# The last edge pass of a graph network on one core: edge rows loaded turned, indices staged by ten batches, and another order of VectorE's work

**Profile.** How to read it: one execution, slowest core, us unless ns; L and a number is a source line. 1 busy time by engine, 2 the same in 40 slices (tenths; PEclk the granted TensorE clock), 3 DMA queues, 4 the chain that set the end, 5 groups by cost and what they waited for, 6 DMA issues and landing times. The chain is left out here.

```text
span 6241.4 us, 131196 instructions
## 1 busy us (share of the span) xinstructions
PE 4684.1 (75%) x34493; PEld 3765.7 (60%) x34494; DVE 3888.5 (62%) x12908; ACT 2901.7 (46%) x6046; POOL 3083.4 (49%) x3290
## 2 busy tenths in 40 slices
PE   0003777777772787777739999999998599999997
PEld 0002677777762777777725665445444488888886
DVE  8884666666657776777777777100000588888887
ACT  4001444444441444444426666000000499999997
POOL 3660777777764677777700000000000178888885
PEclk9998999999995899999969999999999799999998
DMA  1001222222242122222202333556555244444444
GB/s 36 1 2 44 53 54 54 54 54 54 54 44 52 44 53 53 53 53 53 53 5 114 143 143 152 203 191 207 199 191 171 80 143 140 139 139 140 138 138 118
DMA packets 347635, 594.93 MB, mean 95 GB/s; under 512 B 76767, under 2 KB 222128, under 8 KB 347216
## 3 DMA queue, kind: packets, MB, share of 16 engines
q1 hardware_dynamic: 237024, 348.44, 16.5%
q0 software_dynamic: 110192, 242.20, 16.0%
HBM read 483.72 MB, written 107.48 MB: 95 GB/s over the span
## 5 line engine op out<-in xcount | busy, mean ns | idle before, releaser
L1317 POOL DMA_INDIRECT rings<-tab,stage_idx x1840 | 1787.9, 972 | 583.2 <-issue 559.3
L1288 POOL DMA_INDIRECT rings<-tab,stage_idx x880 | 912.7, 1037 | 238.5 <-issue 199.8
L1278 POOL COPY stage_idx<-dst_idx 128x4 int32 (+1 forms) x220 | 87.8, 399 | 1793.9 <-POOLq L2188 1792.6
L1616 ACT ACTIVATE slab_b<-a_x 128x512 f32<-128x512 f32 x460 | 274.7, 597 | 1356.5 <-PE a_x L1584 1342.3
L1582 PE MATMUL a_x<-quarter,rings 128*128 128x128 f32 x3680 | 858.5, 317 | 0.0
L1523 DVE SCALAR_TENSOR_TENSOR slab_acc<-slab_acc,slab_b,a_o 128x129 f32 x1840 | 637.9, 347 | 346.9 <-PE a_o L1602 263.2
L1581 PE MATMUL a_x<-far_bf,slab_b 128*128 128x128 bf16 x1840 | 417.3, 227 | 546.8 <-DVE slab_b L1509 287.7
L1584 PE MATMUL a_x<-own,quarter 128*128 x3680 | 754.1, 289 | 0.0
L1892 PE MATMUL bs_a<-rings,slab_h 128*128 128x512 bf16 (+1 forms) x1911 | 701.5, 369 | 12.5 <-DMA rings<-adjacency 12.5
L1892 PE MATMUL bs_a<-rings,slab_b 128*128 128x512 bf16 (+1 forms) x1911 | 701.9, 369 | 0.0
L1892 PE MATMUL bs_a<-rings,slab_a 128*128 128x512 bf16 (+1 forms) x1911 | 701.7, 369 | 0.0
(11 more groups left out here) (426 smaller groups left out, 9740.8 us busy)
## 6 DMA issues: line engine op xcount, KB each, us to landing
rings<-adjacency SPq DMA_DIRECT2D x338, 512.0 KB
adjacency<-rings SPq DMA_DIRECT2D x169, 512.0 KB, 2.6
rings<-in_edge SPq DMA_DIRECT2D x880, 64.0 KB
rings<-tab,stage_idx POOLq DMA_INDIRECT x2720
tab<-rings SPq DMA_DIRECT2D x52, 131.0 KB, 2.2
tab<-rings SPq DMA_DIRECT2D x26, 256.0 KB, 2.1
grouped<-slab_acc POOLq DMA_INDIRECT x245, 2.1
out<-slab_x SPq DMA_DIRECT2D x1, 3072.0 KB
```

What stands on the lines that cost most here:

```text
L1288: pool.indirect_dma_start(out=place[:, before, k, :], out_offset=None, in_=table, in_offset=bass.IndirectOffsetOnAxis(ap=stage[:, before, ...
L1317: pool.indirect_dma_start(out=place[:, r, k, :], out_offset=None, in_=table, in_offset=bass.IndirectOffsetOnAxis(ap=stage_idx[:, half * AR ...
```

**Timings so far.**

- median of 3 runs: 6248.3 us (6248.07 to 6255.58)
- profiled execution: 6244.44 us, span 6241.4 us
- busy in the span: TensorE 4684.1 us (75%), VectorE 3888.5 (62%), ScalarE 2901.7 (46%), GpSimd 3083.4 (49%)
- mean granted TensorE clock: 0.94 of full speed

**Reference program.**

```python
src, dst = edge_index
z = jnp.concatenate([x[dst], x[src], edge_attr], axis=-1)   # 3 x 128 numbers an edge
gate = jax.nn.sigmoid(z @ W_f + b_f)
core = jax.nn.softplus(z @ W_s + b_s)
msg = gate * core
agg = jax.ops.segment_sum(msg, dst, num_segments=x.shape[0])
return x + agg
```

**Patch.**

- An input `edge_t`, the edge attributes turned (128 x 106250), is added. SyncE loads [features x 128 edges] pieces of it, 512 bytes a partition, straight as the matmul's operand; TensorE's transposes of edge rows and ScalarE's copies of them go. SyncE waits for `projected` in place of `joined`.
- For edges out of order (not this input) `sort_edges` first builds a sorted, turned table; on this input its body is skipped behind a test on each engine.
- GpSimd uses `feed` with a ring of four slots: it copies forty index columns once in ten batches, where `gathers` copied four a batch.
- The turned one-hots use both `tp` banks in turn, so TensorE waits for the copy of two batches ago.
- TensorE no longer waits for the gathered rows; VectorE does, ahead of its addition to `zp`.
- VectorE's four node additions stand one by one between its other operations; `split` is signalled behind the gate's half alone, `cored` behind the core's.
- ScalarE widens the one-hots to float32 at the end of its step, told by `widened`.

```diff
...
         grouped = dram("grouped", [SLOTS + P * GROUPS, GROUP], I32)
         adjacency = dram("adjacency", [GRPS * ITEMS // KEEP, P, KEEP * SPAN * P], BF16)
         pairs = dram("pairs", [ROWS + 1, 2 * P], I32)
+        sorted_edge_t = dram("sorted_edge_t", [D, TILES * P])
         tab0 = dram("tab0", [NB * P, W_ATT])
         tab1 = dram("tab1", [NB * P, W_ATT])
         tab2 = [dram(f"tab2_{n}", [NB * P, D]) for n in range(3)]
...
             steps(pool, BATCHES, ring, 1, step, head=2)
-        def feed(pool, tag, table, order, place, got, freed):
+        def feed(pool, tag, table, order, place, got, freed, ring=ARING):
...
                     turn = first + half
                     pool.wait_ge(staged, turn + 1)
                     for r in range(ARING):
-                        if not (opening and half == 0):
-                            pool.wait_ge(freed, (turn - 1) * ARING + r + 1)
+                        slot = (half * ARING + r) % ring
+                        if not (opening and half * ARING + r < ring):
+                            pool.wait_ge(freed, turn * ARING + r - ring + 1)
                         hold_wait(pool, passed)
                         if r == ARING - 1 and not (closing and half == TURNS - 1):
                             fetch(1 - half, turn + 1)
                         for k in range(U):
                             pool.indirect_dma_start(
-                                out=place[:, r, k, :], out_offset=None, in_=table,
+                                out=place[:, slot, k, :], out_offset=None, in_=table,
                                 in_offset=bass.IndirectOffsetOnAxis(
                                     ap=stage_idx[:, half * ARING + r, k:k + 1], axis=0)
-                            ).then_inc(got[r], 16)
+                            ).then_inc(got[slot], 16)
             pairs_of_turns = order["count"] // (ARING * TURNS)
             fetch(0, 0)
...
                     ordered_only(sp, body)
-        def gated(tag, table, edge_rows, own_gate, own_core, sums):
+        def sort_edges(tag, edge_rows, table_t):
+            turned, copied = sem(f"{tag}_turned"), sem(f"{tag}_copied")
+            stored = [sem(f"{tag}_stored{r}") for r in range(2)]
+            ring = rows[:, 0:RING * U * D].rearrange("p (r k f) -> p r k f", r=RING, k=U)
+            out_t = [rows2[:, r * U * P:(r + 1) * U * P] for r in range(2)]
+            with ExitStack() as local, nc.Block() as block:
...
+        def gated(tag, table, edge_t, sorted_t, own_gate, own_core, sums):
             hot_ready, turned, copied, joined = (sem(f"{tag}_{n}") for n in ("hot", "turned", "copied", "joined"))
             projected = sem(f"{tag}_projected")
             logged, split, gate_ready, sent = (sem(f"{tag}_{n}") for n in ("logged", "split", "gate", "sent"))
             mixed, merged, cleared, chain = (sem(f"{tag}_{n}") for n in ("mixed", "merged", "cleared", "chain"))
+            widened, cored = sem(f"{tag}_widened"), sem(f"{tag}_cored")
             ring = rows[:, :].rearrange("p (r k f) -> p r k f", r=RING, k=U)
             ering = rows2[:, :].rearrange("p (r k f) -> p r k f", r=RING, k=U)
             home = slab_h
...
             hot = [tiles4(a[:, 0:512]) for a in spare + [by_dst["noloop"]]]
             hot_t = [tiles4(work(512)) for _ in range(2)]
-            edge_t = [tiles4(work(512)) for _ in range(2)]
             soft = [tiles4(work(1024)) for _ in range(2)]
             both = [tiles4(work(1024)) for _ in range(2)]
             gate = [a[:, :, 0:D] for a in soft]
...
                 @block.gpsimd
                 def _(pool):
-                    from_table = (table, by_dst["idx"], stage_idx, ring, got)
-                    from_edges = (edge_rows, by_dst["edge"], stage_edge, ering, edge_got)
-                    ordered = is_in_order(pool)
-                    with pool.If(ordered == 0):
-                        gathers(pool, tag, [from_table, from_edges], joined)
-                    with pool.Else():
-                        gathers(pool, tag + "o", [from_table], joined)
+                    feed(pool, tag, table, by_dst, ring, got, joined, RING)
                 @block.sync
                 def _(sp):
                     def step(s, r):
                         if past(s, RING):
-                            sp.wait_ge(joined, s - (RING - 1))
+                            sp.wait_ge(projected, s - (RING - 1))
                         first = nc.values_load_multi_w_load_instructions(
                             by_dst["edge"][0:1, bass.ds(s * U, U)], engines=[sp.engine], min_val=0, max_val=E - P,
                             skip_runtime_bounds_check_because="the first edges are clamped to E - P")[1]
                         for k in range(U):
-                            sp.dma_start(ering[:, r, k, :], edge_rows[bass.ds(first[k], P), :]
+                            sp.dma_start(ering[:, r, k, :], edge_t[:, bass.ds(first[k], P)]
+                                         ).then_inc(edge_got[r], 16)
+                    def sorted_step(s, r):
+                        if past(s, RING):
+                            sp.wait_ge(projected, s - (RING - 1))
+                        for k in range(U):
+                            sp.dma_start(ering[:, r, k, :], sorted_t[:, bass.ds(s * (U * P) + k * P, P)]
                                          ).then_inc(edge_got[r], 16)
                     ordered = is_in_order(sp)
                     with sp.If(ordered == 1):
                         steps(sp, BATCHES, RING, 0, step)
+                    with sp.Else():
+                        steps(sp, BATCHES, RING, 0, sorted_step)
...
                                 dve.wait_ge(merged, (s - 5) * U + k)
                                 dve.tensor_tensor(acc, acc, op[1 - r][:, k, :], ALU.add).then_inc(merged, 1)
-                        if past(s, 4) and within(s, BATCHES + 4):
+                        later = past(s, 4) and within(s, BATCHES + 4)
+                        if later:
                             q = s - 4
                             dve.wait_ge(logged, q + 1)
                             dve.scalar_tensor_tensor(gate[r], both[r][:, :, 0:D], 0.0, soft[r][:, :, 0:D],
-                                                     ALU.min, ALU.subtract)
-                            dve.scalar_tensor_tensor(core[r], both[r][:, :, D:2 * D], 0.0, soft[r][:, :, D:2 * D],
-                                                     ALU.max, ALU.add).then_inc(split, 1)
+                                                     ALU.min, ALU.subtract).then_inc(split, 1)
                         if past(s, 5):
                             dve.wait_ge(mixed, s - 4)
                         merge(0)
-                        merge(1, 2)
-                        if past(s, 4) and within(s, BATCHES + 4):
+                        if later:
+                            dve.scalar_tensor_tensor(core[r], both[r][:, :, D:2 * D], 0.0, soft[r][:, :, D:2 * D],
+                                                     ALU.max, ALU.add).then_inc(cored, 1)
+                        merge(1)
+                        if within(s, BATCHES):
+                            if past(s, 2):
+                                dve.wait_ge(widened, s - 1)
+                                dve.wait_ge(turned, s - 1)
+                            dve.tensor_tensor(hot_bf[r], lanes(lane_bf), numbers(s), ALU.is_equal
+                                              ).then_inc(hot_ready, 1)
+                        merge(2)
+                        if later:
                             dve.wait_ge(gate_ready, q + 1)
-                            dve.wait_ge(split, q + 1)
+                            dve.wait_ge(cored, q + 1)
                             dve.tensor_tensor(core[r], core[r], gate[r], ALU.mult).then_inc(sent, 1)
                         merge(3)
-                        if within(s, BATCHES):
-                            if past(s, 2):
-                                dve.wait_ge(copied, s - 1)
-                            dve.tensor_tensor(hot_bf[r], lanes(lane_bf), numbers(s), ALU.is_equal
-                                              ).then_inc(hot_ready, 1)
                         if past(s, 2) and within(s, BATCHES + 2):
                             dve.wait_ge(projected, s - 1)
+                            arrived(dve, got, s - 2, (r4 - 2) % RING, 16 * U)
                             dve.tensor_tensor(both[r], zp[r][:], ring[:, (r4 - 2) % RING, :, :], ALU.add
                                               ).then_inc(joined, 1)
...
                         r = r4 % 2
                         if within(s, BATCHES):
                             pe.wait_ge(hot_ready, s + 1)
-                            arrived(pe, got, s, r4, 16 * U)
-                            arrived(pe, edge_got, s, r4, 16 * U)
-                            if past(s, 1):
-                                pe.wait_ge(copied, s)
+                            if past(s, 2):
```

(66 more changed lines are left out.)

**After the run.** The kernel needs nearly the same time, 0.25% less.

The changed kernel takes 6234.24 us (median of 8 runs, 6231.07 to 6244.03) against 6250.72 us for the kernel before, timed beside it. The ratio is 0.9975, with an interval of 0.9964 to 0.9986: 16.5 us less, a third of what was forecast and outside the range. The profiled execution's span is 6231.8 us.

The account below looks back on a forecast made before the run. GpSimd was taken to bound the last edge pass at 5.63 us a batch; the smaller index copy saves 45 us, shorter gathers up to 55 more, likeliest 55 less about 5 for the block: 6198 us, between 6160 and 6225.

Parts of the forecast that it names:

- GpSimd bounds the pass: Last edge pass: GpSimd's gathers, gaps and index copy take 5.63 us a batch, 1239 us, never standing still for another engine.
- The copy's price: GpSimd, last edge pass: index copy shrinks from 0.40 to about 0.04 us a batch; with gaps counted, 45 us less.
- the extra gaps: GpSimd, last edge pass: gathers behind a wait keep a fixed gap, so about 0.15 to 0.2 us a batch comes back.
- A gather costs 1037 ns or less after the change: GpSimd, last edge pass: gathers of 1037 ns make a batch 4 x (1.037 + 0.31) + 0.04 = 5.43 us.
- some of the excess over 972 ns would go: GpSimd's gathers, last edge pass: attention passes' gathers take 972 ns; up to 55 us more can be won.
- VectorE more densely busy holding up GpSimd more: Last edge pass: VectorE, more densely busy, may hold up GpSimd more, against the gather gain; no size given.
- Slower loads of the turned edge rows: Last edge pass: 512-byte strided reads could bring edge loads late, ending near 6300 us; chance of slower overall 0.03.
- The new block's own cost: One more block with its test and barrier: about 5 us, taken off the saving.

**Why the prediction missed its range.**

**GpSimd bounds the pass: right.** Before, its gathers, gaps and copies filled the whole pass (912.7 + 238.5 + 87.8 = 1239 us for 220 batches, 5.63 us each), with no wait over 0.3 us in its middle. It was still full after the change (1235.5 us). TensorE, ScalarE and VectorE lost 56, 100 and 40 us of busy time in a stretch of 1260 us, and the pass gained almost nothing from it.

**The copy's price: right.** Staging forty indices once in ten batches cut the copies from 87.8 to 7.6 us, and the extra gaps took 27.4 us back, where 33 to 44 us were forecast. With the staging put alone into the kernel before, the time fell from 6238.62 to 6197.01 us, 41.6 us; the forecast for this part was 45 us. What the copy cost was itself in part a hold by VectorE: 0.40 us on average, but 129 of the 220 took under 0.25 us, and of the 91 others 80 began inside an operation of VectorE with two operands in SBUF.

**A gather costs 1037 ns or less after the change: wrong, and this is the step that failed.** The forecast kept that duration, and hoped that some of the excess over 972 ns would go. It named the opposite, VectorE more densely busy holding up GpSimd more, and gave it no microseconds. More densely busy is not what it was, either: in the kernel with VectorE's operations in their old order VectorE was busy for 88% of the middle of the pass and the gathers took 983 ns, in the changed kernel for 79% and they took 1093 ns. What counts is where in VectorE's operations the gathers start. The gathers rose to 1093 ns: 49.3 us over 880 of them, on the engine that bounds. That ate the copy's gain: GpSimd's sum fell by 80.2 - 27.4 - 49.3 = 3.5 us.

**The main cause is VectorE's new order.** With VectorE's operations back in their old order and all else of the change kept, the gathers took 983 ns and the kernel 6127.74 us against 6238.62 us before, a saving of 110.9 us in place of 16.5 us. The 880 gathers fell from 962.0 to 864.7 us, by 97.3 us, and the two ratios, 0.9824 and 0.9975, lie 94 us apart. So the order the change brought costs about 94 us, and the rest of the change is worth about 111 us.

**How the order does it.** Four VectorE operations in a batch read both operands from SBUF. A gather that starts inside one of them is held until it ends: it took 1.35 us when it started 0.1 to 0.2 us into one, 1.28 at 0.2 to 0.3, 1.17 at 0.3 to 0.4, and the free 0.95 us when it started outside, even where such an operation began during the gather. Of 880 gathers, 214 started 0.05 to 0.4 us into one before the change, 360 after it, and 32 with the old order put back. With these four operations reading one operand from PSUM, of the same length and in the new order, 243 started there, all gathers took 949 ns on average and the kernel 6095.18 us: the hold comes from where the operands lie. The change set the four 0.80 us apart by placing node additions between them, and a held gather with its gap often takes 1.60 us, so one held gather can follow another; 151 of the 365 over 1100 ns were followed by one. In the old order VectorE's pattern repeats in 5.1 us and so do four gathers, nearly all at phases where little or nothing holds them.

The Trainium skill, "SBUF — State Buffer", section "Who interferes with whom", names this pair: a VectorE instruction with two SBUF inputs against a GpSimd instruction that reads SBUF. The run with PSUM operands agrees (949 ns, against 1093 with both operands in SBUF).

**What was bought for it.** Taking VectorE's waits between additions off (127.2 us before, 0.7 us after) won nothing: in their place stand 236.7 us of waiting for gathered rows and for TensorE. GpSimd had not been waiting for VectorE's results: in the middle of the pass no gap before a gather was over 0.3 us. With the old order put back VectorE has no slack (88% busy, the rest waits between additions), so at 5.1 us a batch it and GpSimd bound the pass together.

**Slower loads of the turned edge rows: not seen.** This was the forecast's way to a slower kernel. No wait of the pass names an edge load, the DMA share rose from 0.47 to 0.51, and with VectorE's old order all transfers together ran at 153 GB/s, in a pass about 100 us shorter, with no wait for an edge load either.

**A gain the sum had left out.** From the last gather's start to the end took 48.4 us before (6193.0 of 6241.4) and 37.7 us after (6194.1 of 6231.8). Before, the last batches' turning and projecting stood behind their gathers; now only the addition to `zp` does. All five other kernels in which VectorE waits for the gathers end 37 to 38 us after their last one, and the kernel with the staging alone 48.5 us after it. These 10.7 us are the largest part of the 16.5 us that the change brought; from the first gather's start to the last one's it won 4.7 us (1237.8 and 1233.1). In the profiled executions 5.8 us went the other way, as the first gather started later; it starts anywhere from 4947.2 to 4961.0 us in the eight traces. The new block's own cost, forecast at 5 us, is 0.4 us: from the last long VectorE operation ahead of the pass to the first gather it is 9.4 to 9.5 us in the two kernels without the block and 9.9 us in the six with it.

**What stays open.** With only the one-hot moved back the kernel took 6214.88 us, with only core moved straight behind gate 6190.53 us, both against 6239.91 us before. Neither piece explains the old order's 6127.74 us, and though the hold follows from where a gather starts, no rule was found that gives the starts of an order beforehand. The staging alone left the gathers at 1055 ns, while staging, turned edges and the other parts under the same old order gave 983 ns. In the first, 264 gathers started 0.05 to 0.4 us into a two-operand operation, in the second 32; which of the other parts moved the starts was not tested. After the change VectorE's addition to `zp` waited for gathered rows in 152 of 220 batches, which ties its pattern to the gathers; whether this keeps them at a bad phase was not tested either.

**What to carry to other kernels.**

When GpSimd issues gathers back to back and bounds a stage, look at the durations of its gathers by where they start in VectorE's operations, and treat VectorE's operations with two SBUF operands as part of GpSimd's cost. A reordering that removes VectorE's own waits can cost more than it brings: here it took 127 us of waits off an engine that did not bound and put 97 us onto the one that did. Cut the fixed work of the bounding engine first, time each part of a combined change by itself, and try an operand in PSUM where the value lies there anyway (the run that did so here left out the gate, the core, the one-hot and the product, so no complete kernel shows that gain).

**What was not expected of the hardware.**

- A gather's duration hangs on the VectorE operation that runs when it starts. If that one reads two operands from SBUF, the gather is held until it ends: 0.40 us longer (median) when it starts 0.1 to 0.2 us into it, 0.33 at 0.2 to 0.3, 0.22 at 0.3 to 0.4, 0.12 at 0.4 to 0.5, nearly nothing after that. An operation that begins during the gather costs nothing (2078 gathers, none over 0.98 us).
- It is one-sided: 4545 of VectorE's two-operand operations began during a gather, and none took over 0.79 us (0.68 at the median).
- Two adjacent operations (0.68 us each, 0.60 us apart) held no gather for longer than 0.52 us: the 136 that started 0.05 to 0.3 us into the first were held for 0.27 to 0.52 us and then ran, although the second followed at once.
- With 0.40 us a batch taken off the bounding engine, a neighbour's new pattern took more than half of it back (49.3 us over 220 batches, 0.22 us a batch), and no semaphore wait shows it: the mean gap before a gather was 0.30 us both with free gathers (949 ns) and with held ones (1093 ns).
